# Edge attributes twice on the partitions, and their two products on two halves of the array

### What does this kernel compute?

```python
h = jnp.maximum(_layernorm(x, axis=-1), 0.0)          # x: 100000 x 128
msg = jnp.concatenate([h[src], h[dst], edge_attr_64], axis=-1)   # 128 + 128 + 64
hid = jax.nn.relu(msg @ W1 + b1)                      # W1: 320 x 256
msg_out = hid @ W2 + b2                               # W2: 256 x 128
x = x + jax.ops.segment_sum(msg_out, src, num_segments=x.shape[0])
```

### What does the change do?

The attributes are loaded twice, side by side in the free dimension, so that one transpose puts them on partitions 0 to 63 and again on 64 to 127. The two column halves of their weights lie on the two partition halves. In a new function both products of the attributes come first, on the two row halves, and open the two banks; the products of source and target rows follow.

```diff
--- before.py
+++ after.py
@@ -195,7 +195,7 @@
         win_key = sb("win_key", [128, NODE_TURNS, TILES])
         win_w = sb("win_w", [128, NODE_TURNS, TILES])
         w1s, w1d = sb("w1s", [128, 256]), sb("w1d", [128, 256])
-        w1e = sb("w1e", [64, 256])
+        w1e = sb("w1e", [128, 128])
         b1c = sb("b1c", [128, 2])
         w2c = sb("w2c", [128, 2, 128])
         l1w = sb("l1w", [128, 128])
@@ -221,7 +221,7 @@
         rows = sb("rows", [128, 2, 8, 128])
         xn = sb("xn", [128, 8, 128])
         xw = sb("xw", [128, 2, 4, 128])
-        eav = sb("eav", [128, 2, 4, 64])
+        eav = sb("eav", [128, 2, 4, 2, 64])
         halves = sb("halves", [128, 2, 4, 2, 128])
         high, low = halves[:, :, :, 0, :], halves[:, :, :, 1, :]
         idx_row = sb("idx_row", [128, 2, 512])
@@ -241,7 +241,7 @@
         off = sb("off", [128, 4])
         off2 = sb("off2", [128, 4])
         hTs, hTd = sb("hTs", [128, 512]), sb("hTd", [128, 512])
-        eT = sb("eT", [64, 512])
+        eT = sb("eT", [128, 512])
         ehid = sb("ehid", [128, 2, 512])
         mout = sb("mout", [128, 2, 4, 128])
         dout = sb("dout", [128, 2, 4, DW])
@@ -410,7 +410,7 @@
         ea_flat = ea.rearrange("e f -> (e f)")
         last_rows = N - (NODE_TURNS - 1) * 512
         rest = E - (EDGE_TURNS - 1) * 512
-        n_const = 19
+        n_const = 20
 
         def nodes(a, n, count=512):
 
@@ -513,7 +513,7 @@
 
             load_list(sp, list_i[:, 0, :], src, 0)
             load_list(sp, list_i[:, 1, :], dst, 0)
-            consts = [(w1s[:, :], m1_w1[0:128, :]), (w1d[:, :], m1_w1[128:256, :]), (w1e[:, :], m1_w1[256:320, :]),
+            consts = [(w1s[:, :], m1_w1[0:128, :]), (w1d[:, :], m1_w1[128:256, :]), (w1e[0:64, :], m1_w1[256:320, 0:128]), (w1e[64:128, :], m1_w1[256:320, 128:256]),
                       (w2c[:, :, :], m1_w2.rearrange("(c p) n -> p c n", p=128)), (l1w[:, :], l1_w), (gw1[:, :], g_w1),
                       (gw2[:, :, :], g_w2.rearrange("(c p) n -> p c n", p=128)), (l3w[:, :], l3_w)]
             consts += [(to[:, :], of.rearrange("(a n) -> a n", a=1).to_broadcast([128, 128]))
@@ -552,15 +552,16 @@
             def load_attributes(t):
 
                 wait_past(sp, turned, 3 * (t.n - 1))
-                to = eav[:, t.slot(), :, :]
-                if last_turn(t):
-                    flat = ea_flat[t.n * 512 * 64:E * 64]
-                    whole = rest // 128
-                    sp.dma_start(to[:, 0:whole, :], flat[0:whole * 128 * 64].rearrange("(s p f) -> p s f", p=128, f=64)).then_inc(ea_loaded[t.slot()], 16)
-                    sp.dma_start(to[0:rest % 128, whole, :], flat[whole * 128 * 64:].rearrange("(p f) -> p f", f=64)).then_inc(ea_loaded[t.slot()], 16)
-                else:
-                    of = ea_flat[bass.ds(t.n * (512 * 64), 512 * 64)]
-                    sp.dma_start(to, of.rearrange("(s p f) -> p s f", p=128, f=64)).then_inc(ea_loaded[t.slot()], 16)
+                to = eav[:, t.slot(), :, :, :]
+                for c in range(2):
+                    if last_turn(t):
+                        flat = ea_flat[t.n * 512 * 64:E * 64]
+                        whole = rest // 128
+                        sp.dma_start(to[:, 0:whole, c, :], flat[0:whole * 128 * 64].rearrange("(s p f) -> p s f", p=128, f=64)).then_inc(ea_loaded[t.slot()], 16)
+                        sp.dma_start(to[0:rest % 128, whole, c, :], flat[whole * 128 * 64:].rearrange("(p f) -> p f", f=64)).then_inc(ea_loaded[t.slot()], 16)
+                    else:
+                        of = ea_flat[bass.ds(t.n * (512 * 64), 512 * 64)]
+                        sp.dma_start(to[:, :, c, :], of.rearrange("(s p f) -> p s f", p=128, f=64)).then_inc(ea_loaded[t.slot()], 16)
 
             def load_near(t):
 
@@ -1524,8 +1524,7 @@
                 if t2:
                     for j, (to, of, func) in enumerate(((hTs, bank[0], ACT.Relu), (hTd, bank[1], ACT.Relu), (eT, bank[2], ACT.Copy))):
                         act.wait_ge(turned, 3 * t2.n + j + 1)
-                        p = 64 if j == 2 else 128
-                        S.activation(to[:, :], of[0:p, :], func).then_inc(turned_out, 1)
+                        S.activation(to[:, :], of[:, :], func).then_inc(turned_out, 1)
                 if one:
                     act.wait_ge(mlp.norm_ready, one.n + 1)
                     for first, of in ((4, bank[7]), (0, rows4(one).rearrange("p s f -> p (s f)"))):
@@ -1741,24 +1740,31 @@
                                            start=(s == 0 and part is low), stop=(s == tiles - 1 and part is high))
                 return ins
 
+            def hidden_of_edges():
+
+
+                for c in range(2):
+                    of = slice(64 * c, 64 * c + 64)
+                    T.matmul(bank[3 + c][:, :], w1e[of, :], eT[of, :], start=True, stop=False)
+                for c in range(2):
+                    f = slice(128 * c, 128 * c + 128)
+                    T.matmul(bank[3 + c][:, :], w1s[:, f], hTs[:, :], start=False, stop=False)
+                    T.matmul(bank[3 + c][:, :], w1d[:, f], hTd[:, :], start=False, stop=True).then_inc(hid_psum, 1)
+
             def mlp_step(at):
                 t1, t2, t4 = at(1), at(2), at(4)
                 if t2:
                     pe.wait_ge(turned_out, 3 * t2.n + 3)
                     wait_past(pe, hid_out, 2 * t2.n)
-                    for c in range(2):
-                        f = slice(128 * c, 128 * c + 128)
-                        T.matmul(bank[3 + c][:, :], w1s[:, f], hTs[:, :], start=True, stop=False)
-                        T.matmul(bank[3 + c][:, :], w1d[:, f], hTd[:, :], start=False, stop=False)
-                        T.matmul(bank[3 + c][:, :], w1e[:, f], eT[:, :], start=False, stop=True).then_inc(hid_psum, 1)
+                    hidden_of_edges()
                 if t1:
-                    pe.wait_ge(ea_loaded[t1.slot()], 16 * (t1.use() + (2 if last_turn(t1) else 1)))
+                    pe.wait_ge(ea_loaded[t1.slot()], 32 * (t1.use() + (2 if last_turn(t1) else 1)))
                     pe.wait_ge(mlp.xn_ready, t1.n + 1)
                     wait_past(pe, turned_out, 3 * t1.n)
                     turn_rows(bank[0], lambda s: xn[:, s, :]).then_inc(turned, 1)
                     turn_rows(bank[1], lambda s: xn[:, 4 + s, :]).then_inc(turned, 1)
                     for s in range(4):
-                        ins = T.transpose(bank[2][0:64, 128 * s:128 * s + 128], eav[:, t1.slot(), s, :], ident[:, :])
+                        ins = T.transpose(bank[2][:, 128 * s:128 * s + 128], eav[:, t1.slot(), s, :, :].rearrange("p c f -> p (c f)"), ident[:, :])
                     ins.then_inc(turned, 1)
                 if t4:
                     pe.wait_ge(msg_split, t4.n + 1)
@@ -1789,19 +1795,15 @@
                 if t3:
                     pe.wait_ge(turned_out, 3 * t3.n + 3)
                     wait_past(pe, hid_out, 2 * t3.n)
-                    for c in range(2):
-                        f = slice(128 * c, 128 * c + 128)
-                        T.matmul(bank[3 + c][:, :], w1s[:, f], hTs[:, :], start=True, stop=False)
-                        T.matmul(bank[3 + c][:, :], w1d[:, f], hTd[:, :], start=False, stop=False)
-                        T.matmul(bank[3 + c][:, :], w1e[:, f], eT[:, :], start=False, stop=True).then_inc(hid_psum, 1)
+                    hidden_of_edges()
                 if t2:
-                    pe.wait_ge(ea_loaded[t2.slot()], 16 * (t2.use() + (2 if last_turn(t2) else 1)))
+                    pe.wait_ge(ea_loaded[t2.slot()], 32 * (t2.use() + (2 if last_turn(t2) else 1)))
                     pe.wait_ge(mlp.xn_ready, 2 * t2.n + 2)
                     wait_past(pe, turned_out, 3 * t2.n)
                     turn_rows(bank[0], lambda s: xn[:, s, :]).then_inc(turned, 1)
                     turn_rows(bank[1], lambda s: xn[:, 4 + s, :]).then_inc(turned, 1)
                     for s in range(4):
-                        ins = T.transpose(bank[2][0:64, 128 * s:128 * s + 128], eav[:, t2.slot(), s, :], ident[:, :])
+                        ins = T.transpose(bank[2][:, 128 * s:128 * s + 128], eav[:, t2.slot(), s, :, :].rearrange("p c f -> p (c f)"), ident[:, :])
                     ins.then_inc(turned, 1)
                 if t5:
                     pe.wait_ge(msg_split, t5.n + 1)
```

### What does the profiler show before the change?

One profiled execution on the slowest core, in us unless ns is written; L12 is line 12 of the kernel. 1 busy time (PEld: TensorE's weight loads), 2 busy tenths in 40 slices (PEclk: granted clock), 3 DMA queues, 4 the chain that ended last, 5 costly groups with the idle time before them and its releaser, 6 DMA issues.

```text
span 5808.5 us, 118595 instructions
## 1 busy us (share of the span) xinstructions
PE 5117.7 (88%) x30754; PEld 3933.5 (68%) x30754; DVE 3851.2 (66%) x15103; ACT 2535.4 (44%) x6471; POOL 3380.3 (58%) x3207
## 2 busy tenths in 40 slices
PE   3799999999488888879999999999977777688887
PEld 3577676776376776767777777777766667555555
DVE  3455656656399999975555555555567777677776
ACT  1355455554299999971111111111123333355554
POOL 5477777777555555543333333333267777677776
PEclk7899999999799999999999999999999999999999
DMA  9866666666366666653343333433367777666666
GB/s 305 250 142 147 145 142 146 142 145 138 57 191 194 191 190 193 192 182 117 116 120 116 118 119 116 121 116 118 107 188 246 245 241 247 204 192 190 192 190 174
DMA packets 609446, 970.67 MB, mean 167 GB/s; under 512 B 158347, under 2 KB 261893, under 8 KB 608303
## 3 DMA queue, kind: packets, MB, share of 16 engines
q1 hardware_dynamic: 463204, 762.29, 41.8%
q0 software_dynamic: 145792, 206.63, 16.6%
q10 hardware_dynamic: 331, 0.58, 0.0%
HBM read 683.58 MB, written 336.72 MB: 176 GB/s over the span
## 4 chain that ended last, share of the span: by engine, by line
PE 52%; DVE 15%; DMA 14%; issue 10%; POOL 7%; DVEq 1%; SPq 1%; ACT 0%; POOLq 0%; ACTq 0%
PE bank L1885 12%; PE bank L1890 12%; POOL rows L805 6%; DMA rows<-x,wgidx 6%; PE bank_pair L1787 4%; DMA x<-in_x_dram 3%; PE bank L1796 3%; DMA rows<-z,wgidx 3%; DVE stats L996 3%; PE bank_pair L1975 3%; PE bank L1794 3%; PE bank L1825 3%; PE bank_pair L1814 3%; PE bank L1795 3%; PE bank_pair L1956 2%
## 5 line engine op out<-in xcount | busy, mean ns | idle before, releaser
L805 POOL DMA_INDIRECT rows<-x,wgidx x1176 | 1123.6, 955 | 628.0 <-ACT xn L1482 303.0
L805 POOL DMA_INDIRECT rows<-h,wgidx x588 | 556.3, 946 | 1076.8 <-DVE wgidx L1310 915.4
L1590 ACT ACTIVATE nhid<-bank,gb 128x512 f32<-128x512 f32 x392 | 269.4, 687 | 1381.8 <-PE bank L1890 1381.8
L1323 DVE TENSOR_SCALAR eq<-node_no,win_key 128x352 fp32r<-128x352 f32 (+2 forms) x2352 | 763.1, 380 | 16.8 <-PE bank_pair L1956 13.1
L1956 PE MATMUL bank_pair<-rows,eq 128*128 128x128 f32 x4704 | 582.6, 282 | 214.5 <-DMA rows<-z,wgidx 120.3
L805 POOL DMA_INDIRECT rows<-z,wgidx x588 | 606.6, 1032 | 239.3 <-issue 164.3
L1885 PE MATMUL bank<-gw,nhid 128*128 128x128 f32 x6272 | 736.3, 276 | 1.8 <-issue 1.8
L1885 PEld LDWEIGHTS bank<-gw,nhid 128*128 128x128 f32 x6272 | 716.0, 192 | 3.4 <-issue 3.4
L1956 PEld LDWEIGHTS bank_pair<-rows,eq 128*128 128x128 f32 x4704 | 551.2, 195 | 245.9 <-issue 245.8
L1890 PE MATMUL bank<-nT,gw 128*128 128x512 f32 x1568 | 706.9, 594 | 0.0
L1931 PE MATMUL bank<-eq,xw 128*128 128x512 f32 (+2 forms) x1176 | 410.5, 486 | 170.9 <-DVE eq L1323 170.8
(11 more groups left out here) (202 smaller groups left out, 9923.9 us busy)
## 6 DMA issues: line engine op xcount, KB each, us to landing
na<-x SPq DMA_DIRECT2D x392, 256.0 KB
x<-nt SPq DMA_DIRECT2D x196, 256.0 KB
h<-no SPq DMA_DIRECT2D x196, 256.0 KB
na<-h SPq DMA_DIRECT2D x196, 256.0 KB
nb<-dinv_rows SPq DMA_DIRECT2D x196, 256.0 KB
z<-no SPq DMA_DIRECT2D x196, 256.0 KB
na<-z SPq DMA_DIRECT2D x196, 256.0 KB
nb<-x SPq DMA_DIRECT2D x196, 256.0 KB
```

The source lines that it names most:

```text
L805: pool.indirect_dma_start(rows4(t)[:, s, :], None, of, bass.IndirectOffsetOnAxis(ap=wgidx[:, t.slot(4), s:s + 1], axis=0))\
L1323: ins = V.tensor_scalar(reached(eq[:, t.slot(), s, :], s).bitcast(F32R), reached(node_no[:, :], s), win(win_key, t)[:, s:s + 1], None, ALU ...
L1590: S.activation(nhid[:, c, :], bank[1 + c][:, :], ACT.Relu, bias=gb1[:, c:c + 1]).then_inc(ghid_act, 1)
```

### How fast was the old version?

| | us |
|---|---|
| median of 3 runs | 5812.68 (5803.09 to 5882.86) |
| profiled execution, its own time | 5810.26 |
| span of the profile | 5808.5 |
| TensorE busy, whole span | 5117.7 (88%) |
| GpSimd busy, whole span | 3380.3 (58%) |
| stretch 500 to 900 us (edge network): TensorE busy | 400.00 of 400 |
| the same stretch: VectorE / ScalarE / GpSimd busy | 242.21 / 203.65 / 310.26 |
| the same stretch: granted clock, DMA share | 1.00, 0.65 |
| stretch 60 to 170 us (opening of the edge network): DMA share, GB/s | 1.01, 348 |
| last gather and last message product of the edge network start at | 1451.90 and 1478.69 |

### What happened to the run time?

The kernel now needs 0.89% more time.

| | before | after |
|---|---|---|
| median of 22 runs each | 5815.59 (5797.73 to 5890.68) | 5878.85 (5869.73 to 5889.96) |
| span of the profile | 5808.5 | 5888.1 |
| first scatter of the edge network starts | 228.0 | 234.3 |
| its last gather starts | 1451.9 | 1521.9 |
| its last scatter starts | 1552.4 | 1624.5 |

The ratio is 1.0089, with a 95% interval of 1.0064 to 1.0113: the kernel became slower.

A forecast was written before the change was run, and what follows sets the result against it. The prediction took GpSimd's turn, with its 13.15 us floor, to bound the edge network's gain: 5812 − 29 (shorter scatter waits) + 3 (second load in the opening) = 5786 us, 8 times in 10 between 5758 and 5816.

The forecast's parts named there:

- TensorE's turn falls by 0.7 to 1.2 us: Edge network: 64-row products moved to the front, side by side, cut TensorE's 13.68 us turn to about 12.5 to 13.0.
- TensorE's gain can't be had in full: Edge network: GpSimd turns in 13.64 us, floor 13.15, and its scatters end the stage; at most 44 us can be gained.
- GpSimd's wait for its scatters, about 0.5 us a turn, shrinks and gives back 0.3 to 0.35 us, 29 us in all: Edge network, some 88 turns behind the opening: part of GpSimd's 0.49 us wait a turn goes, saving 29 us.
- The second load of the attributes costs 3 us in the opening: Eight opening turns of the edge network, limited by the copy at about 348 GB/s: 0.13 MB more a turn costs 3 us.
- the added 256-byte packets delay each scatter by 0.3 us more than the gain: 5838 us: Strongest slower case, edge network: later scatter landings make GpSimd's turn 13.9 us, adding 26 us to 5812.

### Why was the prediction wrong?

The main cause, shown by the runs: the change made TensorE faster than GpSimd, and that costs the kernel nearly all of the 63 us between the medians. In the edge network TensorE's turn of 13.68 us had timed SyncE's loads, so that in each turn they lay in the same two places among GpSimd's scatters. With a TensorE that needs 12.48 us they slide, meet the landing of a scatter pair in some turns, and the next pair waits up to 3.2 us. GpSimd's waits for its scatters, beyond the usual 0.30 us between two, rose from 0.65 to 1.35 us a turn, its turn from 13.67 to 14.38, and GpSimd's last scatter ends the stage. Leaving the attributes' products out of the kernel before, with nothing else touched, gave 5879 us too; the change with the old order of products, and so the old pace, gave 5817 us.

- *TensorE's turn falls by 0.7 to 1.2 us.* Right: by 1.20 (13.68 to 12.48). The two 64-row products share 1.06 us, what one of them took before.
- *TensorE's gain can't be had in full, because GpSimd, at 13.64 us a turn, comes next and its scatters end the stage.* Right, and the chain of waits after goes through GpSimd. (The last message products of the kernel before start at 1488.43 us and not at the 1478.69 of the table of times; the last scatter starts 64 us after them.)
- *GpSimd's wait for its scatters, about 0.5 us a turn, shrinks and gives back 0.3 to 0.35 us, 29 us in all.* **This step failed.** The wait doubled, from 0.65 to 1.35 us a turn: 90 turns at 0.7 us are 63 us, of the 63.7 us that the stretch from first scatter to last gather grew by. The prediction took the 13.15 us of GpSimd's own work for a floor that a faster TensorE would let it approach. It had even said that the scatters land behind loads that TensorE's pace triggers, but took that pace for the harm, where it was the protection. The trace of the kernel before showed it: of the two scatter pairs of a turn one waited 0.14 to 1.15 us beyond the usual and the other 0.0 us, turn after turn, which is no random overlap, but a place.
- *The second load of the attributes costs 3 us in the opening.* Not shown. The first scatter came 6.3 us later with the change (234.3 for 228.0 us), and 6.0 us later with the second load and the old pace; but it came 4.7 us later, too, in the kernel before without the attributes' products, where nothing is loaded twice. So only 1.3 to 1.6 us are left for the second load in these single executions, and what moved the rest is open.
- *On the other side, the added 256-byte packets delay each scatter by 0.3 us more than the gain: 5838 us.* The right direction by the wrong cause, and too small: with the second load cut to one partition in the loop the kernel still took 5872 us, and with the second load at the old pace GpSimd's waits stayed at 0.65 us.

That the place of the loads counts, with their amount and TensorE's work the same, is shown by a pair of runs with all the change's transfers and its fast TensorE. With the near loads (the four of 384 rows around the target tiles) tied to a landing and all other loads right behind them the kernel took 5961 us (waits 2.4 us a turn); with the others tied to the other pair's landing, 5831 us (0.63 us). That takes back 48 of the 63 us, and no more: the median stays 19 us above the kernel before's (the ratio is 1.0001, 0.9961 to 1.0040). GpSimd's gathers took 1068 ns on average there for 1017, which is 0.2 us a turn, some 18 us over 90 turns. With the near loads all but gone and all other loads in place the kernel took 5827 us and the waits 0.56 us a turn. The Trainium skill, "DMA: Bandwidth & Descriptors", in "Issuing engines are not separate DMA queues", says that DMAs issued by SyncE and by GpSimd run on the same 16 engines and interleave. The landings agree: they took 3.3 us from the second scatter's start with no loads about, 5.0 beside the near loads, 6.3 beside all of SyncE's.

Open: in the profiled executions the part behind the edge network's last scatter grew by 7.5 us, in passes that the change doesn't touch. It took 4252 to 4264 us in the eight kernels profiled, the longest in the kernel after, whose profiled execution (5890 us) was also the longest of its 22; so these 7.5 us may be no more than the spread between executions. Whether the kernel before ever loses its two places is not known: no trace was taken of one of its executions of 5879 us or more. Nor was it tried whether some third place of the loads, with both pairs free of them, would bring GpSimd to its floor.

### What carries over to other kernels?

Before speeding up the engine that sets the pace, ask what it times. Where its beat releases transfers, and another engine with almost the same turn (here 13.64 for 13.68 us) waits for landings of its own, the beat may be what keeps the two apart; take the waits of the second engine turn by turn, and see whether they always stand at the same place. If they do, a faster first engine can lose more than it gives. Waits that tie the large loads to the second engine's landings can restore the places, if they are spread over its turn and not all tied to one landing (5831 us against 5961); in this kernel they only took back most of the loss, and nothing was gained over the 5812 us before.

### What was not expected of the hardware?

- The time from the start of a pair's second scatter to the pair's landing doubled, from 3.3 to 6.3 us, by where SyncE's loads fall. In the kernel with the 6.3 us the core's DMA share was only 0.58, less than the 0.65 of the kernel before.
- How sharp that is: near loads that began 1.5 to 3 us ahead of the second scatter made the next pair wait 0.74 us on average, those that began 0 to 1.5 us ahead 2.32 us, and those that began 3 to 4.5 us ahead 0.15 us (the kernel after).
- Two fp32 products of 64 rows, each of two instructions issued one behind the other, overlap in full: 1.06 us for all four instructions, where the two of one product took 1.05 before.
